# A 17-tap graph convolution rebuilt around pairs of batches, as nested three-product filters over node phases modulo 4

**Profiler page.** One profiled execution on the slowest core, in us unless ns is written; L12 is line 12 of the kernel. 1 busy time (PEld: TensorE's weight loads), 2 busy tenths in 40 slices (PEclk: granted clock), 3 DMA queues, 4 the chain that ended last, 5 costly groups with the idle time before them and its releaser, 6 DMA issues.

```text
span 367.0 us, 6541 instructions
## 1 busy us (share of the span) xinstructions
PE 352.7 (96%) x2240; PEld 315.8 (86%) x2240; DVE 315.9 (86%) x630; ACT 192.4 (52%) x335; POOL 182.1 (50%) x266
## 2 busy tenths in 40 slices
PE   7888999999999999999999999999999999999991
PEld 5766989989898998989889898998989899898991
DVE  4798897988889899888989889898988979888765
ACT  4664647455374645537454553745555374454631
POOL 5875372644636264364536527453552736355321
PEclk9999999999999999999999999999999999999997
DMA  7631022050401304041130404004050310400000
GB/s 222 272 104 68 5 80 93 0 171 3 152 19 47 124 0 171 0 143 29 36 136 0 171 0 140 31 15 156 0 171 0 111 61 0 145 0 29 2 30 29
DMA packets 8221, 27.25 MB, mean 74 GB/s; under 512 B 1040, under 2 KB 1680, under 8 KB 6160
## 3 DMA queue, kind: packets, MB, share of 16 engines
q1 hardware_dynamic: 8208, 27.08, 21.3%
HBM read 22.88 MB, written 4.19 MB: 74 GB/s over the span
## 4 chain that ended last, share of the span: by engine, by line
PE 88%; DVE 6%; ACT 2%; issue 1%; POOL 1%; DMA 1%; SPq 0%; POOLq 0%; DVEq 0%
PE ps_gate L350 9%; PE ps_gate L351 9%; PE ps_gate L352 9%; PE ps_conv L351 9%; PE ps_conv L352 9%; PE ps_conv L350 9%; PE ps_acc L350 8%; PE ps_acc L352 8%; PE ps_acc L351 8%; PE ps_dist L399 4%; PE ps_gate L378 2%; PE ps_gate L490 2%; PE ps_dist L388 1%; PE ps_gate L380 1%; DMA w_all<-in_conv 1%
## 5 line engine op out<-in xcount | busy, mean ns | idle before, releaser
L999 POOL TENSOR_TENSOR att_lo<-att,att_hi 128x512 fp32r<-128x512 f32 x48 | 66.4, 1397 | 117.1 <-ACT att_hi L602 117.1
L350 PE MATMUL ps_conv<-h_hi,w_hi 128*128 128x256 f32 x288 | 82.5, 287 | 1.1 <-DVE w_lo L893 1.1
L351 PE MATMUL ps_conv<-h_lo,w_hi 128*128 128x256 f32 x288 | 81.2, 282 | 0.0
L352 PE MATMUL ps_conv<-h_hi,w_lo 128*128 128x256 f32 x288 | 81.0, 281 | 0.0
L602 ACT ACTIVATE att_hi<-att 128x512 fp32r<-128x512 f32 x64 | 40.1, 628 | 37.7 <-DVE att L776 37.7
L350 PEld LDWEIGHTS ps_conv<-h_hi,w_hi 128*128 128x128 f32 x288 | 54.4, 189 | 1.3 <-issue 1.3
L351 PEld LDWEIGHTS ps_conv<-h_lo,w_hi 128*128 128x128 f32 x288 | 54.4, 189 | 0.9
L776 DVE TENSOR_TENSOR att<-kern,maskT 128x512 f32<-128x512 f32 x64 | 45.8, 718 | 10.8 <-ACT kern L595 9.8
L352 PEld LDWEIGHTS ps_conv<-h_hi,w_lo 128*128 128x128 f32 x288 | 54.5, 189 | 0.0
L595 ACT ACTIVATE kern<-ps_dist 128x512 f32<-128x512 f32 x64 | 38.1, 595 | 20.3 <-PE ps_dist L399 19.2
L621 ACT ACTIVATE tanh_r<-ps_gate,half_bias 128x512 f32<-128x512 f32 (+1 forms) x16 | 10.8, 674 | 54.1 <-PE ps_gate L352 54.1
(11 more groups left out here) (158 smaller groups left out, 946.4 us busy)
## 6 DMA issues: line engine op xcount, KB each, us to landing
maskT<-in_maskT SPq DMA_DIRECT2D x16, 1024.0 KB, 5.0
xT_new<-in_xT SPq DMA_DIRECT2D x16, 256.0 KB, 2.6
out_dram<-o_nat SPq DMA_DIRECT2D x15, 256.0 KB, 2.2
w_all<-in_conv SPq DMA_DIRECT2D x1, 576.0 KB, 6.5
w_all<-in_gate SPq DMA_DIRECT2D x1, 576.0 KB, 9.6
w_all<-in_conv SPq DMA_DIRECT2D x2, 256.0 KB, 3.4
out_dram<-o_nat SPq DMA_DIRECT2D x2, 128.0 KB, 1.7
wm<-in_msg SPq DMA_DIRECT2D x1, 66.0 KB, 2.1
```

What stands on the lines that cost most here:

```text
L350: nc.tensor.matmul(dst, lhs_hi, rhs_hi, start=start, stop=False)
L351: nc.tensor.matmul(dst, lhs_hi, rhs_lo, start=False, stop=False)
L352: return nc.tensor.matmul(dst, lhs_lo, rhs_hi, start=False, stop=stop)
L999: nc.gpsimd.tensor_tensor(att_lo[:, c, :], att[:, c, :], att_hi[:, c, :].bitcast(F32), ALU.subtract).then_inc(att_lo_made[c], 1)
```

**Starting point.**

- time, median of 3 runs: 369.43 us (369.23 to 369.79)
- profiled execution: its own time, its span: 368.79 us, 367.0 us
- mean granted TensorE clock: 0.994
- TensorE matmul busy: 352.7 us (96%), 2240 matmuls
- TensorE weight load busy: 315.8 us (86%)
- VectorE busy: 315.9 us (86%), 630 instructions
- ScalarE busy: 192.4 us (52%), 335 instructions
- GpSimd busy: 182.1 us (50%), 266 instructions
- chain that ended last: TensorE 88%, VectorE 6%, ScalarE 2%
- DMA: 27.25 MB, mean 74 GB/s

**Computes.**

```python
# x: (16, 512, 128), adj (mask): (16, 512, 512); all float32; d = 128
xc = transpose(x, (0, 2, 1))
h = relu(_bn(_conv1d(xc, conv1_w, 0), ...))          # 1 tap, 128 -> 128 channels
h = _bn(_conv1d(h, conv2_w, 8), ...)                 # 17 taps, 128 -> 128 channels
x_conv = transpose(relu(h + xc), (0, 2, 1))
s = x @ w_se.T + b_se                                # 3 coordinates a node
dist = sq[:, :, None] + sq[:, None, :] - 2.0 * einsum('bnd,bmd->bnm', s, s)
A = exp(-dist) * mask
msg = relu(x @ w_msg.T + b_msg)
x_nmp = einsum('bnm,bmd->bnd', A, msg)
gi = concatenate([x_conv, x_nmp], -1) @ w_ih.T + b_ih
gh = x @ w_hh.T + b_hh
r = sigmoid(gi_r + gh_r); z = sigmoid(gi_z + gh_z)
nn_ = tanh(gi_n + r * gh_n)
out = layernorm(x + (1.0 - z) * nn_ + z * x)
```

**Patch.** The kernel works on 8 pairs of batches, unrolled. Nodes are split by their number modulo 4, and the filter of two products and their sum is applied twice: nine short filters of 4 or 5 taps, 40 tap products a pair of batches (120 matmuls, before 156). Each product is over 256 columns, 128 of each of the two batches, read as two runs of 128. Differences of phases replace the sum; GpSimd makes them (VectorE for the first pair), ScalarE and VectorE split nine phase tiles of 2 x 132 columns a pair. Sums of the weights, in five groups, are made on VectorE during the first pair. The messages are plain fp32 matmuls of 132 columns, without splitting. The normalisation goes from VectorE to ScalarE, with one more small product on GpSimd, the sum with x goes to GpSimd, and many results are written back to PSUM or in place instead of to tiles of their own. The gates are done in halves of 512 columns, odd phases and even phases of both batches.

```diff
-    W_CONV1 = 0
...
-    GROUPS = [(W_CONV1, 1), (W_ODD, 4), (W_ODD + 4, 4), (W_EVEN, 5), (W_EVEN + 5, 4),
-              (W_SUM + 1, 4), (W_SUM + 5, 4), (W_HH, 3), (W_IH_X, 3), (W_IH_NMP, 3)]
+    GROUPS = {"conv1": (W_CONV1, 1, W_CONV1), "A": (W_16, 9, W_16), "MA": (W_SS, 4, S_A), "MC": (W_OS, 4, S_B),
+              "C": (W_ODD, 8, W_ODD), "MB": (W_ES, 4, W_ODD), "B": (W_EVEN, 8, W_EVEN),
+              "hh": (W_HH, 3, 6), "ihx": (W_IH_X, 3, 0), "ihn": (W_IH_NMP, 3, 3)}
...
+        def near(eng, p):
+            return eng.tensor_tensor(tile_pair(I2, TILE, L), tile_pair(PH1, 1, L), tile_pair(PH3, 0, L), ALU.subtract)
+        def far(eng, p):
+            return eng.tensor_tensor(tile_pair(I7, (I4 - I7) * TILE, L), tile_pair(PH0, TILE - 1, L, shift=1),
+                                     tile_pair(PH3, 0, L), ALU.subtract)
...
-                for c in (R, GI, GH, Z):
...
-                    nc.tensor.matmul(ps_gate[:, c, 0:2 * MC], xT_hi[:, k, node],
-                                     wm_split[:, :, :].rearrange("p h m -> p (h m)"), start=True, stop=False)
-                    last = nc.tensor.matmul(ps_gate[:, c, 0:MC], xT_lo[:, k, node], wm_split[:, 0, :],
-                                            start=False, stop=True)
+                for c in range(NCH):
+                    first = b * Q + c % 2 * P
+                    last = nc.tensor.matmul(ps_msg(p, b)[:, c // 2, c % 2 * MC:(c % 2 + 1) * MC],
+                                            x[p % 3][:, c // 2, first:first + P], wm[:, :], start=True, stop=True)
...
-            conv_steps = ([(ps_acc[:, 0:RW], W_ODD + j, 1, j, RW) for j in range(ODD)]
-                          + [(ps_conv[:, 0:HALF], W_EVEN + j, 0, j, HALF) for j in range(EVEN)]
-                          + [(ps_conv[:, HALF:N], W_SUM + j if j else W_EVEN, 2, j, HALF)
-                             for j in range(EVEN)])
+            def product(dst, taps, tile):
+                i = tile - I1
+                for j, w in enumerate(taps):
+                    last = weight_matmul(dst.rearrange("p (b t) -> p b t", t=P), w, ph_hi[:, i, :, j:j + P],
+                                         ph_lo[:, i, :, j:j + P], j == 0, j == len(taps) - 1)
+                return last
...
+            def conv_a1(p):
+                weights_ready(p, "A")
+                pe.wait_ge(ph_lo_made[0], pair(p))
+                if p > 0:
+                    pe.wait_ge(y_made, half(p - 1, 0))
+                product(ps_ac[:, 0:Q], four(W_SE) + [W_16], I2)
...
+            turn_rows(0)
+            conv_a1(0)
+            kernel_chunk(0, 0)
...
+            for p in range(1, NP):
+                more = p + 1 < NP
+                kernel_chunk(p, 0)
+                kernel_chunk(p, 1)
+                turn_y(p - 1, 0)
+                conv_a1(p)
+                conv_a2(p)
+                kernel_chunk(p, 2)
+                conv_ma(p)
+                conv_mc(p)
...
+                conv_b2(p)
+                if more:
+                    messages(p + 1, 0)
+                neighbours(p, 1)
+                if more:
+                    messages(p + 1, 1)
+                gates(p, 0)
+                if more:
+                    turn_rows(p + 1)
+                gates(p, 1)
...
+            def kernel_exp(p, c):
+                act.wait_ge(dist_done, chunk(p, c))
+                nc.scalar.activation(ps_dist[:, c % 2, :], ps_dist[:, c % 2, :], ACT.Exp, scale=-1.0
...
+            def lo_phases(p, i):
...
+                nc.vector.tensor_tensor(ph_lo[:, 3 * i:3 * i + 3, :, :].rearrange("p s b l -> p (s b) l"),
+                                        phases[:, tiles, :, 0:L].rearrange("p s b l -> p (s b) l"),
+                                        ph_hi[:, 3 * i:3 * i + 3, :, :].bitcast(F32).rearrange("p s b l -> p (s b) l"),
+                                        ALU.subtract).then_inc(ph_lo_made[i], 1)
...
+            def normalise(p, h):
...
+                    last = nc.scalar.activation(o_nat[:, c, :], PS_Y[h][:, i * P:(i + 1) * P], ACT.Identity,
+                                                bias=shift_ln[:, c:c + 1], scale=rstd[:, c:c + 1])
...
+            sum_weights("A", S_A, every_other_tap(W_EVEN), every_other_tap(W_ODD))
+            sum_weights("A", S_B, every_other_tap(W_EVEN + 1), every_other_tap(W_ODD + 1))
...
+            lo_weights("A")
```

More of the change, by code:

```diff
@@ L114, in gnn_program @@
[L114 to L136, removed]
@@ L161, in gnn_program, with ps_msg @@
+        def ps_msg(p, b):
+            return ps_dist if p == 0 and b == 1 else ps_misc
+        x0_loaded = [sem(f"x0_loaded{h}") for h in range(2)]
+        x_loaded = [sem(f"x_loaded{k}") for k in range(3)]
         mask_loaded = [sem(f"mask_loaded{k}") for k in range(2)]
@@ L255, in done @@
[L255 to L277, removed]
+        shift_ln_made = sem("shift_ln_made")
@@ new lines, in pair, with half, chunk, every_other @@
+        def pair(p):
+            return p + 1
+        def half(p, h):
+            return 2 * p + h + 1
+        batch = half
+        def chunk(p, c):
+            return CH * p + c + 1
+        def every_other(p, c):
+            return NCH * p + c // 2 + 1
+        def slot(p, c):
+            return (CH * p + c) % RING
+        def cols(h):
+            return slice(h * H, (h + 1) * H)
+        def nodes(p, h):
+            return x[p % 3][:, 1 - h, :]
+        def by_phase(a):
+            return a.rearrange("p (k s) -> p s k", s=2)
@@ new lines, in _ @@
+            sp.dma_start(staged[:, 0:9, :], gate_in).then_inc(wgate_loaded, 16)
+            load_x(2)
+            for p in range(NP):
+                if p + 1 < NP:
+                    sp.wait_ge(att_made, chunk(p, NCH - 1))
+                    load_mask(p + 1, 0)
+                if p > 0:
+                    store(p - 1, 0)
+                    if p + 2 < NP:
+                        sp.wait_ge(y_turned, half(p - 1, 1))
+                        load_x(p + 2)
+                    store(p - 1, 1)
+                if p + 1 < NP:
+                    sp.wait_ge(att_made, chunk(p, CH - 1))
+                    load_mask(p + 1, 1)
@@ L346, in _ @@
+            for h in range(2):
+                store(NP - 1, h)
+            for h in range(2):
+                sp.wait_ge(out_stored[h], 16 * NP)
         @block.tensor
@@ L384, in turn_rows, with conv1 @@
-            def turn_rows(j):
-                pe.wait_ge(rows_made, done(j))
-                for g in range(NCH // 2):
-                    last = nc.tensor.transpose(ps_dist[:, 0, g * P:(g + 1) * P],
+            def conv1(p, h):
+                pe.wait_ge(x_lo_made, half(p, h))
+                if p > 1 and h == 0:
+                    pe.wait_ge(cand_made, half(p - 2, 1))
+                elif p > 0 and h == 1:
+                    pe.wait_ge(h1_taken, half(p, 0))
+                elif p > 0:
+                    pe.wait_ge(msg_sum_made, batch(0, 0))
+                k = p % 2
+                weight_matmul(ps_conv1(p, h), W_CONV1, x_hi[:, k, cols(h)], x_lo[:, k, cols(h)], True, True
+                              ).then_inc(conv1_done, 1)
@@ L389, in turn_rows, with kernel_chunk @@
+            def turn_rows(p):
+                pe.wait_ge(rows_made, pair(p))
+                if p > 0:
+                    pe.wait_ge(gh_n_made, half(p - 1, 0))
+                for g in range(NCH):
+                    last = nc.tensor.transpose(PS_ROWS[:, g * P:(g + 1) * P],
                                                rows[:, 2 * g:2 * g + 2, :].rearrange("p c r -> p (c r)"), ident[:, :])
                 last.then_inc(rows_turned, 1)
-            def kernel_chunk(b, c):
+            def kernel_chunk(p, c):
@@ L482, in turn_y @@
[L482 to L490 removed]
+                    pe.wait_ge(dist_lhs_made, pair(p))
+                    pe.wait_ge(dist_rhs_made, pair(p))
@@ new lines, in kernel_chunk @@
+                    if p > 0:
+                        pe.wait_ge(cand_made, half(p - 1, 0))
+                elif c >= 2 and c % 2 == 0:
+                    pe.wait_ge(att_made, chunk(p, c - 2))
+                elif c >= 2:
+                    pe.wait_ge(odd_att_lo_made, every_other(p, c - 2))
+                b = c // NCH
+                nc.tensor.matmul(ps_dist[:, c % 2, :], dist_lhs[:, c * P:(c + 1) * P], dist_rhs[:, b * N:(b + 1) * N],
+                                 start=True, stop=True).then_inc(dist_done, 1)
@@ new lines, in conv_mc, with conv_c1, conv_c2 @@
+            def conv_mc(p):
+                weights_ready(p, "MC")
+                pe.wait_ge(ph_lo_made[1], pair(p))
+                if p > 0:
+                    pe.wait_ge(reset_made, half(p - 1, 1))
+                product(ps_b[:, 0:Q], four(W_OS), I7).then_inc(mc_done, 1)
+            def conv_c1(p):
+                weights_ready(p, "C")
+                pe.wait_ge(a_part_made, pair(p))
+                product(ps_ac[:, 0:Q], four(W_ODD, 2), I8)
+            def conv_c2(p):
```

(330 more changed lines are left out.)

1267 lines of the change are left out of this document (566 added, 701 removed).

**Forecast.** The prediction took TensorE to bound the kernel where the change acts. It wrote 369.4 - 34.6 + 6 + 5 + 2 + 10 = 348 us, then leaned lower to 346 us, 80% between 329 and 362.

**Outcome.** Run time went down by 6.2%.

The kernel after takes 347.0 us (345.51 to 347.19) where the kernel before takes 369.42 (369.23 to 369.79): a ratio of 0.938, 95% interval 0.936 to 0.940. The profiled execution has a span of 345.1 us, against 367.0.

A forecast was written before the change was run, and what follows sets the result against it.

The forecast's parts named there:

- 34.6 us for 36 matmuls a pair: Steady pairs, TensorE: 36 of 156 convolution matmuls go, at 0.12 us each, 4.3 us a pair, 34.6 over eight pairs.
- 6 us for unsplit fp32 messages: Messages on TensorE: half the matmuls but no known pace, 0.5 us a batch more, 6 us with the freed split wait.
- 10 us for two nearly full queues: Steady pairs: TensorE and VectorE, both nearly full, wait for each other now and then, 1.3 us a pair, 10 us.
- 36 us a pair on VectorE: Steady pair: VectorE's operations, splits, casts and statistics take some 36 us, beside 38 us that TensorE would need.
- its smaller items: VectorE's steady pair: three splits of 792 columns, two message splits, casts and statistics, within the some 36 us.
- 5 us for a longer start: First pair: more weights summed and split before the first tap, where TensorE already idles 2 of 10 us; 5 us.
- 2 us for the end on 512 columns: Tail of the kernel: it works on 512 columns instead of 256, which costs 2 us.
- The way to the slower side: VectorE becomes the limit, splits slowed, about 44 us a pair, longer start, near 378 us; slower given 0.09.

**Why the prediction was right in its time and wrong in its sum.**

**Main cause.** The kernel is 22 us faster because TensorE, which bounds it, has 36 of 156 convolution matmuls fewer in a pair of batches at an unchanged 0.12 us each: a steady pair went from 43.2 to 39.1 us. With 36 matmuls of zeros put back the pair took 43.2 us again. That the saving arrives in full is owed, as far as it was tested, to a second part of the rebuild, which took VectorE from 38.5 to 29.0 us a pair. With the same matmuls removed from the kernel before, its time fell only to 362.9 us (42.5 us for two batches); with some of VectorE's work removed there as well, to 349.0 (40.5; one run each). With needless VectorE work added to the kernel after, up to 38.6 us a pair, the pair took 43.3 us and the kernel 373.6.

**The sum was added wrongly.** The prediction took 34.6 us off 369.4 and added 6, 5, 2 and 10 us for what gives some of it back. That is 357.8 us; it wrote 348 and leaned to 346. The measured 347.0 agrees with the number written, not with the terms, which forecast 11 us too much. So the closeness of 346 is luck: a slip of 10 us in the addition stood against terms that were 11 us too slow. The stated range, 329 to 362, holds either number. Term by term:

**34.6 us for 36 matmuls a pair: right.** 43.2 - 39.1 = 4.1 us a pair, 33 us over eight, against 4.3 and 34.6. With the 36 matmuls put back into every pair of the kernel after the time rose by 30.7 us, as the first pair has waits in which some of them cost nothing. Two runs of 128 columns went at the pace of one run of 256, as assumed.

**6 us for unsplit fp32 messages: wrong.** A batch's messages took 0.81 us instead of 0.88, so some 1 us less over 16 batches. Half the instructions, each recorded as two matmuls, cost about the same.

**10 us for two nearly full queues, TensorE's and VectorE's, that wait for each other: it came to nothing, as the load was wrong.** The prediction put 36 us a pair on VectorE; it had 29.0, and TensorE waited for nothing in the steady pairs. Two things explain most of the 7 us. The estimate added about 35 durations of some 0.70 us, while back-to-back operations of 512 columns start 0.60 us apart: 3.5 us. And it carried over a duration stretched beside GpSimd: the message split, two of them a pair, fell from 1742 to 818 ns: 1.8 us. The rest is not settled, as the prediction gives no figures for its smaller items. The mechanism itself exists: with needless work that brought VectorE to 38.6 us a pair, the price was 4.2 us a pair, more than the 1.3 that the prediction gave for 36.

**5 us for a longer start: too small.** The first two batches ended 6.2 us later where the steady gain alone would have them 4.1 earlier, so the start costs 10.3 us more. (The last pair returns some of that: the rest of the kernel gained 31.5 us, 2.7 more than seven times 4.1, because two batches' first convolutions and messages instead of one's are now done ahead.) The prediction saw the weight sums and the idle TensorE, but not two things. TensorE first works at 7.2 us instead of 1.3 (there on zeros, with the first data at 5.1), and waits another 5.8 us for the distance rows. And after that wait its clock is at the lower of its two levels, 1.2 GHz: the granted clock is 0.73 of full over 20 to 30 us (0.50 from 19 to 25), and the first 256-column taps start 0.21 us apart instead of 0.12. With TensorE kept busy by zero matmuls over those waits, the kernel took 343.1 us, 3.9 less; part of that is that the messages no longer stood behind eight zero matmuls. The page "TensorE: Matmul & The Clock Gate" of the Trainium skill, section "Part 1: The HAM clock gate", has the array at 1.2 GHz when idle and 2.4 GHz when busy; the two paces of the taps agree with it, in the order and nearly in the factor.

**2 us for the end on 512 columns: 3.5 us.** From the last gate matmul to the end it is 11.9 us instead of 8.4; TensorE waits 2.8 us of it for the last blend.

**The way to the slower side** was VectorE as the limit at some 44 us a pair and 378 us. It did not come, as VectorE had 29.0. How it would have gone is shown by the kernel after with VectorE loaded to 38.6 us a pair: 43.3 us a pair and 373.6 us, 1.1% slower than the kernel before.

Not settled: what in the old one-batch order keeps the last 1.6 us in two batches after VectorE's relief, and how much of the 4.2 us a pair under added VectorE work is load and how much is delay of the parts that it stood before.

**What to carry to other kernels.**

Removing work from the engine that is busy all the time pays only down to the next engine's own chain: here, with VectorE 89% busy in the kernel before, 0.7 of the 4.3 us a pair taken off TensorE came through. So work out the second engine's time in the new period before the first one's saving is counted, by distances of starts and not by mean durations, and ask of each stretched duration whether the change keeps what stretched it. And add the terms once more before the number is written down.

**What the runs showed of the hardware.**

An addition of 512 columns with both inputs in SBUF took 0.68 us on VectorE alone and up to 1.54 beside GpSimd's work; in the kernel after with its first pair reordered, GpSimd's small operations on the rows took 1.31, 0.69 and 1.00 us beside VectorE's splits instead of 0.65, 0.22 and 0.27. VectorE's low part of the attention with one input in PSUM took 677 to 692 ns in all 32 places, also where GpSimd ran a split or a product at the same time. The Trainium skill's page "SBUF — State Buffer", section "Who interferes with whom", says that a VectorE instruction with two SBUF inputs contends with a GpSimd instruction that reads SBUF, and that one with at most one such input, outside the two-port modes, does not. The trace agrees with both halves, by the numbers above. So GpSimd's work, moved 2.7 us earlier, came to lie under VectorE's and gained nothing: the rows turned at 20.37 us instead of 20.41.

In the kernel after TensorE's clock was at the lower level, 1.2 GHz, after a wait of 5.8 us: taps started 0.21 us apart from 21.3 to 24.6 us and 0.12 from 25.5. No such wait is in the kernel before after its first matmul, and its granted clock stays at 1.00 to the end of its gates. At the very start the record and the pace differ: the granted clock of the kernel after reads 1.00 over the first 10 us, while matmuls of 512 columns start 0.43 us apart there instead of 0.23, so the pace is the surer sign.
